# A cross-attention block in another order on every queue, with its first key weights loaded in four chunks

**Profile.** One profiled execution on the slowest core, in us unless ns is written; L12 is line 12 of the kernel. 1 busy time (PEld: TensorE's weight loads), 2 busy tenths in 40 slices (PEclk: granted clock), 3 DMA queues, 4 the chain that ended last, 5 costly groups with the idle time before them and its releaser, 6 DMA issues.

```text
span 932.1 us, 12065 instructions
## 1 busy us (share of the span) xinstructions
PE 908.1 (97%) x4164; PEld 478.3 (51%) x4164; DVE 592.0 (64%) x987; ACT 386.5 (41%) x1012; POOL 373.6 (40%) x399
## 2 busy tenths in 40 slices
PE   7999989999999999998999999999999999999998
PEld 5888623444445788833444444444444444444443
DVE  4988696877775888868788886667542343232112
ACT  1384385565454176367455555544212111111111
POOL 0086224445541039213446774256545425341111
PEclk9999999999999999999999999999999999999999
DMA  9845251345877625312344486710010101001001
GB/s 325 321 169 171 69 135 34 69 80 113 170 176 218 215 98 176 89 24 29 62 79 96 87 190 165 232 23 12 12 57 12 23 34 32 15 12 46 1 1 45
DMA packets 147521, 91.34 MB, mean 98 GB/s; under 512 B 120450, under 2 KB 121090, under 8 KB 146436
## 3 DMA queue, kind: packets, MB, share of 16 engines
q1 hardware_dynamic: 146740, 89.94, 36.1%
q10 hardware_dynamic: 720, 0.62, 0.2%
HBM read 56.99 MB, written 4.19 MB: 66 GB/s over the span
## 4 chain that ended last, share of the span: by engine, by line
PE 88%; DVE 6%; DMA 2%; POOL 1%; issue 1%; ACT 1%; SPq 0%; ACTq 0%; DVEq 0%; POOLq 0%
PE pair L1089 17%; PE kvp L1124 17%; PE pair L1139 17%; PE acc L1109 16%; PE kvp L1032 12%; PE pair L1052 5%; DVE vreg L805 2%; DMA ls<-ctxT_dram 1%; PE acc L1044 1%; PE kvp L1070 1%; PE pair L1070 1%; PE acc L1070 1%; DVE tot L826 1%; DVE mreg L758 1%; DVE qk_bias L979 0%
## 5 line engine op out<-in xcount | busy, mean ns | idle before, releaser
L979 DVE SCALAR_TENSOR_TENSOR qk_bias<-qk_bias,up 128x512 f16<-128x512 f32 x64 | 73.9, 1155 | 194.3 <-POOL qk_bias L541 194.3
L1139 PE MATMUL pair<-mreg,qk_bias 128*128 128x512 f16 x768 | 176.1, 379 | 2.5 <-DVE qk_bias L979 2.4
L1089 PE MATMUL pair<-mreg,hT 128*128 128x512 f16 x768 | 170.6, 379 | 1.1 <-issue 1.1
L684 ACT ACTIVATE qk_bias<-kvp,vec,dn_f 128x512 f32<-128x512 f32 x64 | 49.8, 778 | 209.5 <-PE kvp L1124 209.2
L1124 PE MATMUL kvp<-mreg,vreg 128*128 128x512 f16 x576 | 132.1, 379 | 0.0
L620 ACT ACTIVATE ls<-ls,ntop 128x64 f32<-128x64 f32 x512 | 125.2, 333 | 0.0
L1139 PEld LDWEIGHTS pair<-mreg,qk_bias 128*128 128x128 f16 x768 | 74.9, 98 | 93.7 <-DVE qk_bias L979 3.8
L1089 PEld LDWEIGHTS pair<-mreg,hT 128*128 128x128 f16 x768 | 75.0, 98 | 92.7 <-issue 2.7
L1109 PE MATMUL acc<-vreg,pt_hi 128*128 128x512 f16 x512 | 115.7, 379 | 0.5 <-DMA pt_hi<-ph 0.5
L541 POOL TENSOR_SCALAR qk_bias<-qk_bias,up 128x512 f16<-128x512 f32 x64 | 45.6, 713 | 166.5 <-ACT qk_bias L684 166.2
L1124 PEld LDWEIGHTS kvp<-mreg,vreg 128*128 128x128 f16 x576 | 56.4, 98 | 68.0
(11 more groups left out here) (103 smaller groups left out, 1188.4 us busy)
## 6 DMA issues: line engine op xcount, KB each, us to landing
vreg<-weights_dram SPq DMA_DIRECT2D x48, 512.0 KB, 6.1
ls<-w_dram SPq DMA_DIRECT2D x32, 256.0 KB, 3.4
mreg<-weights_dram SPq DMA_DIRECT2D x15, 512.0 KB, 5.4
x<-x_dram SPq DMA_DIRECT2D x4, 1024.0 KB, 5.6
vreg<-w_dram SPq DMA_DIRECT2D x4, 1024.0 KB, 5.4
mreg<-w_dram SPq DMA_DIRECT2D x4, 1024.0 KB, 7.0
y_dram<-x SPq DMA_DIRECT2D x16, 256.0 KB, 2.1
ls<-ctxT_dram ACTq DMA_DIRECT2D x4, 128.0 KB, 5.8
```

What stands on the lines that cost most here:

```text
L684: a.activation(g32[:, f % 2], kvp[f % 2][:], ACT.Gelu, scale=dn_f[:, 0:1], bias=vec[:, o:o + 1]).then_inc(s_gelu, 1)
L979: v.scalar_tensor_tensor(gh[:, slot, 1], g32[:, slot], up[:, UP_G:UP_G + 1], gh[:, slot, 0], ALU.mult, ALU.subtract).then_inc(s_g, 1)
L1089: last = t_.matmul(pairs[slot][:, grp * BLK:(grp + 1) * BLK], hT[:, slot, half * C + c, :], m16[:, grp * GH:(grp + 1) * GH, b, c, mhalf, : ...
L1139: last = t_.matmul(pairs[q // 2][:, (q % 2) * BLK:(q % 2 + 1) * BLK], gh[:, f % 2, half, q * P:(q + 1) * P], w[:, whalf], start=(f == 0 an ...
```

**Timings so far.**

| | before |
|---|---|
| median of 3 runs (lowest to highest) | 935.98 us (934.16 to 937.71) |
| the profiled execution | 933.96 us |
| its span | 932.1 us |
| TensorE matmul (PE) busy | 908.1 us, 97% |
| VectorE (DVE) busy | 592.0 us, 64% |
| ScalarE (ACT) busy | 386.5 us, 41% |
| GpSimd (POOL) busy | 373.6 us, 40% |
| share of TensorE in the chain that ended last | 88% |
| granted TensorE clock, mean | 1.0 |

**Reference program.**

```python
def _cross_attention(q_in, kv_in, wq, bq, wk, bk, wv, bv, wo, bo, bias_k, bias_v):
    qh = (q_in @ wq + bq).reshape(b, q_len, H, K)      # H, K = 16, 128
    kh = (kv_in @ wk + bk).reshape(b, t, H, K)
    vh = (kv_in @ wv + bv).reshape(b, t, H, K)
    kh = jnp.concatenate([kh, jnp.broadcast_to(bias_k, (b, 1, H, K))], axis=1)
    vh = jnp.concatenate([vh, jnp.broadcast_to(bias_v, (b, 1, H, K))], axis=1)
    logits = jnp.einsum('bqhk,bthk->bhqt', qh, kh) / scale
    weights = jax.nn.softmax(logits, axis=-1)
    ctx = jnp.einsum('bhqt,bthk->bqhk', weights, vh).reshape(b, q_len, H * K)
    return ctx @ wo + bo

for each of the two layers:
    x = x + _cross_attention(_layer_norm(x, ln_scale, ln_offset), xf, ...)
h = _layer_norm(x, ln_mlp_scale, ln_mlp_offset)
x = x + jax.nn.gelu(h @ w_fc1 + b_fc1, approximate=False) @ w_fc2 + b_fc2
```

**Modification.** At the start the sync queue now loads the four context chunks and then the second head's key weights; the scalar queue loads the first head's key weights in four chunks of 128 columns, and a chunk's matmul waits for its context and its weights on one semaphore. In the M stage the scale of the second group of heads is computed between the low halves of heads 6 and 7 instead of ahead of them, the bias products of the last two heads move behind the first low halves, and three of the look-ahead maxima move to the value stage. In the VW stage TensorE does 8 blocks, half of the second logits tile, 5 blocks, its other half, and the other 19 blocks; ScalarE and VectorE follow with orders of their own, by blocks instead of by pairs of heads. The row of constants uses the other accumulator and is awaited by the second attention tile, not the first; the third logits tile waits for each half of its banks by itself. In the MLP the low half of the second gelu block goes ahead of two weight conversions, and the next batch's row work starts one block later in the first batch (on GpSimd and ScalarE too, not shown).

```diff
-            for h in range(2):
-                sp.dma_start(mreg[:, h, 0:BLK], w_d[0, WK, h]).then_inc(s_wk0[h], 16)
+            for c in range(C):
+                sp.dma_start(cT[:, c, :], ctx_d[:, c * BS:(c + 1) * BS]).then_inc(s_ctx0[c], 16)
+            sp.dma_start(mreg[:, 1, 0:BLK], w_d[0, WK, 1]).then_inc(s_wk0, 16)
...
-            def vw_hi(l, j):
-                for b in range(B):
-                    k = B * (J * l + j) + b
-                    act.wait_ge(s_vwmm, k + 1 if b == 0 else B * (J * l + j + 1))
-                    a.activation(v16[:, b, j, 0], vw_bank[(B * j + b) % VW_BANKS], ACT.Copy,
+            def vw_hi(l, first, end):
+                for k in range(first, end):
+                    j, b = divmod(k, B)
+                    act.wait_ge(s_vwmm, B * (J * l + j) + (1 if b == 0 else B))
+                    a.activation(v16[:, b, j, 0], vw_bank[k % VW_BANKS], ACT.Copy,
...
-                act.dma_start(cT[:, c, :], ctx_d[:, c * BS:(c + 1) * BS]).then_inc(s_ctx0[c], 16)
+                act.dma_start(mreg[:, 0, c * P:(c + 1) * P], w_d[0, WK, 0][:, c * P:(c + 1) * P]).then_inc(s_ctx0[c], 16)
...
-                rows_hi(base + 2)
-                exps(base)
                 act.wait_ge(s_vwsc, l + 1)
                 act.wait_ge(s_csum, H * (l + 1))
-                vw_hi(l, 0)
-                vw_hi(l, 1)
+                vw_hi(l, 0, 3)
+                rows_hi(base + 2)
+                vw_hi(l, 3, 8)
+                exps(base)
+                vw_hi(l, 8, 17)
                 probs_hi(base)
-                vw_hi(l, 2)
+                vw_hi(l, 17, 21)
+                rows_hi(base + 3)
+                vw_hi(l, 21, B * J)
                 exps(base + 1)
-                vw_hi(l, 3)
-                rows_hi(base + 3)
-                for j in range(4, J):
-                    vw_hi(l, j)
                 act.wait_ge(s_crowmm, l + 1)
-                a.activation(crow[:], acc[0][:], ACT.Copy).then_inc(s_crow, 1)
+                a.activation(crow[:], acc[1][:], ACT.Copy).then_inc(s_crow, 1)
...
+            def m_lo_chunk(l, h, c):
+                dve.wait_ge(s_mhi, 2 * (H * l + h) + c // 2 + 1)
+                last = v.scalar_tensor_tensor(m16[:, h, :, c, 1, :],
+                                              pairs[h % 2][:, c * BS:(c + 1) * BS].rearrange("p (b s) -> p b s", b=B),
+                                              msc[:, h // GH, c:c + 1], m16[:, h, :, c, 0, :],
+                                              ALU.mult, ALU.subtract)
+                if c % 2:
+                    last.then_inc(s_mlo, 1)
...
+            def m_lo_and_scale(l, h, grp):
+                at = gm_layer(l) + 2 * grp
+                o = l * V_LAYER + V_LNS
+                dn_g, up_g = dn[:, UP_M + grp:UP_M + grp + 1], up[:, UP_M + grp:UP_M + grp + 1]
+                m_lo_chunk(l, h, 0)
+                dve.wait_ge(s_gm, 2 + 3 * l + grp)
+                mark(v.tensor_scalar(bound[:, 0:1], gm[:, at:at + 1], gm[:, at + 1:at + 2], bound[:, 1 + l:2 + l],
+                                     ALU.mult, ALU.mult))
+                m_lo_chunk(l, h, 1)
+                marked()
+                mark(v.tensor_scalar(dn_g.bitcast(U32), bound[:, 0:1].bitcast(U32), EXP_MASK, None, ALU.bitwise_and))
+                m_lo_chunk(l, h, 2)
+                marked()
+                mark(v.tensor_scalar(dn_g, dn_g, 2.0 ** -80, None, ALU.max))
+                m_lo_chunk(l, h, 3)
+                marked()
+                mark(v.reciprocal(up_g, dn_g))
+                m_lo_chunk(l, h + 1, 0)
+                marked()
+                mark(v.tensor_scalar(up_g, up_g, TOP, None, ALU.mult))
+                m_lo_chunk(l, h + 1, 1)
+                marked()
+                v.tensor_scalar(msc[:, grp], vec[:, o:o + C], up_g, None, ALU.mult).then_inc(s_msc, 1)
+                mark(v.tensor_scalar(dn_g, dn_g, 1.0 / TOP, None, ALU.mult))
+                m_lo_chunk(l, h + 1, 2)
+                marked()
+                mark(v.tensor_scalar(dn_l[:, grp:grp + 1], dn_g, QK_SCALE / XTOP, None, ALU.mult))
+                m_lo_chunk(l, h + 1, 3)
+                marked()
+                dve.wait_ge(s_msc, G * l + grp + 1)
...
-            def vw_lo(l, j):
-                for b in range(B):
-                    k = B * (J * l + j) + b
-                    dve.wait_ge(s_vhi, k + 1)
-                    v.scalar_tensor_tensor(v16[:, b, j, 1], vw_bank[(B * j + b) % VW_BANKS], up[:, UP_VW:UP_VW + 1],
+            def vw_lo(l, first, end):
+                for k in range(first, end):
+                    j, b = divmod(k, B)
+                    dve.wait_ge(s_vhi, B * J * l + k + 1)
+                    v.scalar_tensor_tensor(v16[:, b, j, 1], vw_bank[k % VW_BANKS], up[:, UP_VW:UP_VW + 1],
...
-                    offset_bias(l, 2 * j)
-                    offset_bias(l, 2 * j + 1)
+                    if j < J - 1:
+                        offset_bias(l, 2 * j)
+                        offset_bias(l, 2 * j + 1)
...
-                    if h == GH - 2:
-                        m_scale(l, 1)
-                    m_lo(l, h)
-                    if h % 2:
-                        look_mag(l, h // 2)
+                    if h < 2:
+                        m_lo(l, h)
+                        offset_bias(l, H - 2 + h)
+                    elif h == GH - 2:
+                        m_lo_and_scale(l, h, 1)
+                    elif h != GH - 1:
+                        m_lo(l, h)
+                    if h == 3:
+                        look_mag(l, 0)
+                    if h % 2 and h > GH:
+                        look_mag(l, (h - GH) // 2 + 1)
...
+                tile_logits(base, 0)
                 norm_rows(base + 2)
-                row_stats(base + 3)
-                tile_top(base)
...
-                vw_lo(l, 0)
-                tile_sums(base)
-                vw_lo(l, 1)
-                tile_top(base + 1)
-                vw_lo(l, 2)
-                probs_lo(base)
+                tile_logits(base, 1)
+                row_stats(base + 3)
+                vw_lo(l, 0, 5)
+                tile_maxima(base)
+                vw_lo(l, 5, 7)
                 norm_rows(base + 3)
                 row_stats(base + 4)
-                vw_lo(l, 3)
-                tile_sums(base + 1)
-                for j in range(4, J):
-                    vw_lo(l, j)
+                vw_lo(l, 7, 8)
+                tile_sums(base)
+                vw_lo(l, 8, 16)
+                tile_logits(base + 1, 0)
+                vw_lo(l, 16, 21)
+                tile_logits(base + 1, 1)
+                vw_lo(l, 21, 29)
+                tile_maxima(base + 1)
+                vw_lo(l, 29, 30)
+                probs_lo(base)
+                vw_lo(l, 30, B * J)
                 for i in range(2, T):
                     late = last_layer and i >= 6
                     q = (i - 6) // 2
-                    tile_top(base + i)
+                    if i == 2:
+                        tile_logits(base + 2, 0)
+                        tile_logits(base + 2, 1)
+                        tile_sums(base + 1)
+                        tile_maxima(base + 2)
+                    else:
+                        tile_top(base + i)
...
-                    more = b + 1 < B and f < 12
-                    g_lo(n)
+                    e = f - 1 if b == 0 else f
+                    m = TPB * (b + 1) + e // 3
+                    more = b + 1 < B and 0 <= e < 12
+                    if n != 1:
+                        g_lo(n)
                         w_lo(MLP_AHEAD + 2)
+                        g_lo(1)
...
-                    if u == 0:
-                        pe.wait_ge(s_wk0[hh], 16)
+                    if u == 0 and hh:
+                        pe.wait_ge(s_wk0, 16)
                     for c in range(C):
                         if u == 0 and hh == 0:
-                            pe.wait_ge(s_ctx0[c], 16)
+                            pe.wait_ge(s_ctx0[c], 32)
...
-            def vw_pair(l, j):
-                pe.wait_ge(s_wo[j], 16 * (l + 1))
-                pe.wait_ge(s_kv, pair_no(l, 1, j) + 1)
-                for b in range(B):
-                    k = B * j + b
+            def vw(l, first, end):
+                for k in range(first, end):
+                    j, b = divmod(k, B)
+                    if b == 0:
+                        pe.wait_ge(s_wo[j], 16 * (l + 1))
+                        pe.wait_ge(s_kv, pair_no(l, 1, j) + 1)
...
+                if i == 2:
+                    pe.wait_ge(s_vlo, B * J * l + 29 + grp)
                 if i >= 2:
-                    pe.wait_ge(s_ls, 2 * (n - 1))
-                for grp in range(G):
-                    for c in range(C):
-                        for half, mhalf in ((0, 0), (0, 1), (1, 0)):
-                            last = t_.matmul(pairs[slot][:, grp * BLK:(grp + 1) * BLK], hT[:, slot, half * C + c, :],
-                                             m16[:, grp * GH:(grp + 1) * GH, b, c, mhalf, :],
```

(96 more changed lines are left out.)

**Forecast.** TensorE was taken to bound the kernel, busy 908 of 932 us. Terms of -2.2 (start), -2.0 (M scale), -6.6 (VW) and -2.0 (gelu) sum to -12.8, less a little for VectorE: 924 us, range 920 to 930.5.

**After the run.** Run time went down by 0.89%.

The changed kernel takes 927.5 us (median of 6 runs, 924.45 to 929.02) against 936.16 us before; the ratio is 0.9911, 95% interval 0.9888 to 0.9934, so 8.7 us less.

The account below looks back on a forecast made before the run.

Parts of the forecast that it names:

- largest term: VW stages: blocks directly after the first logits tile and evictions spread among tile work save 6.6 of 8.4 us.
- The three terms that came true: Start -2.2 us, M stage scale -2.0 us, second gelu block's low half in the MLP -2.0 us.
- TensorE bounds the kernel, and only its idle time can go: Whole kernel: TensorE is busy 908 of 932 us, so a new order can only remove its 24 us idle.
- The stated floor of 920.2 us: Whole kernel: the time if all the named waits go, with the start's 7.0 us counted as 2.7.
- The start: First context chunks: of 7.0 us waiting, 4.1 stays as first landing; paired context and weights save 2.2 of 2.7.
- The feared loss by VectorE: After the start: the earlier start presses VectorE, taking a little off the summed gain of 12.8 us.
- The scale woven into the M stage: M stage: the scale woven into the low halves saves 2.0 of the 2.3 us wait for VectorE.
- The second gelu block's low half: MLP's start: this low half passes two weight conversions, saving 2.0 of the 2.4 us wait.
- The VW stage: Two VW stages lose 4.2 us each to late evictions, not too many; the new order saves 6.6 of 8.4.
- The way to the other side: VW stages: six blocks fill banks before the scale, each loses 4 to 6 us: 937 to 940 us; slower 0.04.

**Why the prediction was right in direction and within its range, and wrong on its largest term.**

The main cause of the measured 8.7 us is that TensorE idles less at three places outside the VW stage: at the start (3.5 us between the two traces), at the middle of the two M stages (2.6 us together) and at the MLP's second block (2.5 us). That is 8.6 us; the VW stages and the row tiles behind them took back 1.7 us, and the two profiled executions lie 6.9 us apart. With the VW stage's old order put back and everything else as changed, the kernel took 926.45 us, ratio 0.9910, against 0.9911 with the new order. The VW order, of which the forecast expected half of its sum, is worth nothing net as it was changed.

That the time fell into the forecast range of 920 to 930.5 us is in part luck. The three terms that came true were forecast at 6.2 us together; at that size, with the VW stages and row tiles as measured, the gain would have been some 4.5 us and the time about 931.5 us, an estimate from the forecast's terms and the two traces.

- **TensorE bounds the kernel, and only its idle time can go: held.** Its busy time stayed at 908 us, its idle time fell from 24.0 to 16.7 us. The stated floor of 920.2 us was not reached.
- **The start, forecast at -2.2 us: right.** The last wait ends at 6.38 instead of 9.18 us, and the M stage starts 3.5 us earlier. With the old loads put back the M stage starts 2.2 us later than in the changed kernel, and the kernel is 2.9 us slower by the ratios (0.9942 against 0.9911, the intervals overlapping a little). One thing was missed: the first pair lands sooner too (TensorE starts at 3.54 instead of 4.13 us). The rest of the 3.5 us is not the start's: the key matmuls behind the wait take 29.48 instead of 30.19 us, but 29.07 with the old loads put back, and 28.57 and 30.02 in two other kernels with the new loads. The feared loss by VectorE did not come: in the run with the old loads the first value matmul is 2.2 us later, as much as the first M product.
- **The scale woven into the M stage, forecast at -2.0 us: right.** Each layer gains 1.3 us between the M stage's and the logits' start, 2.6 in all. The traces carry this; it was not undone by itself. With the three moved maxima put back into the M stage, the second layer's still took 34.86 us, against 35.82 before and 34.54 as changed, so there most of the gain does not come from moving them.
- **The second gelu block's low half, forecast at -2.0 us: right.** The wait of 2.4 us is gone and the lead grows by 2.5 us there; this too was not undone by itself, but in all seven kernels that share the change at most 0.2 us of that wait is left.
- **The VW stage, forecast at -6.6 of 8.4 us: the step that failed.** The traces show -2.0: nothing in the first layer, 2.06 us in the second. The forecast took the evictions for late because of their order, not for too many, and that held: with the VW scale in time no block waited. What failed is that it took the scale to be there when the new order comes for it. In the new order TensorE comes to the fifth block with 5.2 us less work ahead of it (the second logits tile, which now comes behind it), while the all-reduce behind the scale ends 5.3 us later against the first logits (9.4 instead of 4.1 us), and the scale 1.9 us later (10.8 instead of 8.9). The fifth and sixth blocks write where the first logits tile stands and wait until VectorE has taken both its halves, the second of which it now takes behind that scale; so TensorE waits 2.8 and 2.4 us, and in the first layer its clock is then halved for about 3.4 us.
- **Why the scale is late: that the moved maxima cause it is shown; the way through the queues is read from the traces.** The change moves three look-ahead maxima (largest magnitudes of MLP weight blocks, which the VW scale does not use) from the M stage to the value stage. The sync queue issues the last look-ahead load only after the maxima before it, and the transpositions of the rows stand behind that load: the first is issued 3.9 us before the first logits (94.10 and 98.02) instead of 10.0 us, although its rows were ready at 89.67. ScalarE, then GpSimd, wait for it, and the all-reduce ends about 7 us behind GpSimd's row statistics, 5.1 us after its own input was ready. With the three maxima put back in the M stage alone, all VW waits went, both stages took 39.55 us instead of 44.2 and 42.2 (44.2 each before the change), and the kernel took 921.85 us, ratio 0.9864: this one move had cost about 4.4 us net (0.9911 - 0.9864, of 936 us). Net, because the move also spares the first layer's M stage a wait for a look-ahead load: without it that stage took 39.7 instead of 34.7 us. With the scale left late but covered, by the second half of the logits taken early and half a logits tile done after six blocks, the kernel took 921.16 us, ratio 0.9854.
- **A cost that the forecast did not have: the row tiles behind the VW stage lose 1.5 and 2.2 us.** The second tile's softmax now comes after the third tile's logits, so GpSimd's additions of constants, 7.4 us in a row, stand ahead of the fifth tile's rows, and TensorE waits 1.0 and 1.3 us for these to be transposed. With the old VW order no such wait exists. Putting the rows ahead of the last addition removed that wait, but in the first layer a later tile then waited 1.3 us. In the second layer another 0.6 us is a longer wait of the last but one tile's attention (1.1 instead of 0.45), which is as long with the old VW order (1.4 us) and so not the new order's; in the first, 0.5 us stay unsettled.
- **The way to the other side, VW stages longer by 4 to 6 us because blocks fill the banks before the scale exists: close.** The scale was late, but TensorE stopped at the fifth block, for the first logits tile, before the six banks were full; only with these logits taken early did the seventh block wait for a low half, 1.45 and 1.25 us. Against the stages of the run that covers the wait (40.0 us each), the late scale cost 4.2 and 2.2 us, and the waits that the new order saves stood beside it, so the stage came out level in the first layer and shorter in the second.

**What to carry to other kernels.**

When a list is reordered so that a consumer comes earlier, follow its producer back through every queue to the thing that times it: here maxima moved by one stage held up a load, a transposition behind that load, row statistics, an all-reduce and a scale, through VectorE, the sync queue, ScalarE and GpSimd. An average of 81% busy on an engine says that there is room, and here there was; it does not say that what the engine needs is there in time. Fill a wait that can't be shortened with work that is ready, as half a logits tile did here; with it the granted clock stayed at 1.00.

**What the runs showed of the hardware.**

- GpSimd's all-reduce comes late after an ordinary instruction ahead of it in GpSimd's list, not after its input: 6.66, 6.75 and 6.90 us of idle time behind the row statistics of the first layer in three kernels, with the input ready 4.8, 1.6 and 1.6 us before the all-reduce began, and 7.0 us again before GpSimd's next ordinary instruction in the changed kernel. Where an all-reduce directly follows another (at 37.96 us in the changed kernel), it begins 0.1 us after its input. The Trainium skill, GPSIMD Engine Reference, section 2.1 Instruction dispatch, says that the first call of a freshly loaded kernel pays a load of about 6 us that no instruction in the profile shows; the trace agrees in size, with 6.7 to 6.9 us, but here the time is paid again in the second layer (6.25 us in the changed kernel). Whether it is such a load was not tested.
- A single gap of 2.8 us before the fifth VW block was followed by a granted clock of 0.57 over 110 to 114 us, the lower level (1.2 GHz) for most of it; with the gap at 1.45 us in the run that took the logits early it stayed at 1.00. The Trainium skill, TensorE: Matmul & The Clock Gate, Part 1, says that the clock is throttled by default and activity releases it; the trace agrees, as the clock was back at 1.00 from 114 us on with TensorE busy throughout.
- The same start took the first M product to between 34.1 and 36.0 us in the six kernels that share it, and to 37.9 and 39.2 us in the two with the old start: an uncertainty of 1 to 2 us that one trace of each would hide.
- In the first 12 us the changed kernel moved 2.82 MB in 2310 packets, the one before 3.20 MB in 2071, so the new loads moved less in all; TensorE's first matmul came sooner all the same, at 3.54 instead of 4.13 us. Whether the order of the loads or their smaller pieces did it was not tested.
